# One more bank for the row maxima, and three banks shared by the scores and all other products

## The diff under test

Four banks hold the maxima, so the ring divides the 128 units evenly. Three banks hold the scores and all other products, which take them in turn, in the order in which TensorE issues them; the order is written down once, and each product waits for the reader of the product three places before it. The query and key projections come in eight pieces of 256 columns instead of four of 512. Some products move to other units, ScalarE's copies stand in the same unit as the product, and the logits are made in groups of 32 rows and copied out by ScalarE, where VectorE had read them from PSUM.

```diff
-RING = 3
+FRONT, MRING = 3, 4
...
+XT_AT, QK_AT, V_AT = (1, 5), (33, 35, 37, 40, 41, 43, 44, 48), (60, 68)
+OUT_AT, TOK_AT, LOGITS_AT, COUNT_AT, ROWS_AT = (13, 17), (20, 22), 36, 77, (74, 82)
+GATE_AT, CHOOSE_AT = 38, 44
...
+def front_order():
+    yield from (("xt", 0, 0), ("xt", 0, 1), ("wg", 0, 0))
+    yield from (("qk", 0, i) for i in range(2 * 4))
+    yield from (("v", 0, 0), ("v", 0, 1), ("m", 0, 0))
+    for b in range(B):
+        for u in range(SLOTS):
+            yield "score", b, u
+            if b < B - 1:
+                yield from (("xt", b + 1, i) for i, at in enumerate(XT_AT) if at == u)
+                yield from (("qk", b + 1, i) for i, at in enumerate(QK_AT) if at == u)
+                yield from (("v", b + 1, i) for i, at in enumerate(V_AT) if at == u)
...
+FRONT_BANK = {what: n % FRONT for n, what in enumerate(front_order())}
...
-        ps_score, ps_max = banks[:, 0:RING], banks[:, RING:2 * RING]
-        ps_pv, misc = banks[:, 6], banks[:, 7]
+        ps_max, ps_pv = banks[:, FRONT:FRONT + MRING], banks[:, FRONT + MRING]
+        def front(what, b, i=0):
+            return banks[:, 4] if b == B - 1 and what in LATE else banks[:, FRONT_BANK[what, b, i]]
...
             def copy_qk(b, i):
-                o, half = i // 2, i % 2
-                wait(act, qk_psum, 4 * b + i + 1)
+                o, quarter = i // 4, i % 4
+                wait(act, qk_psum, 8 * b + i + 1)
...
-                nc.scalar.activation(parts[:, o, 1, half * HALF:(half + 1) * HALF], misc[:, :],
-                                     ACT.Copy).then_inc(qk_copied, 1)
+                nc.scalar.activation(parts[:, o, 1, quarter * (HALF // 2):(quarter + 1) * (HALF // 2)],
+                                     front("qk", b, i)[:, 0:HALF // 2], ACT.Copy).then_inc(qk_copied, 1)
...
+            def copy_logits(b):
+                wait(act, lg_psum, b + 1)
+                wait(act, route_a, ROUTE_A * b)
+                nc.scalar.activation(gat[:, :, :], front("logits", b)[:, 0:TB * E].rearrange("p (j e) -> p j e", j=TB),
+                                     ACT.Copy).then_inc(lg_taken, 1)
...
-            freed = [None]
-            def misc_free(sem_, value):
-                if freed[0] is not None:
-                    pe.wait_ge(*freed[0])
-                freed[0] = (sem_, value)
+            freed = [None] * 8
+            def take(bank, sem_, value):
+                if freed[bank] is not None:
+                    wait(pe, *freed[bank])
+                freed[bank] = (sem_, value)
+            def take_front(what, b, i, sem_, value):
+                take(4 if b == B - 1 and what in LATE else FRONT_BANK[what, b, i], sem_, value)
+                return front(what, b, i)
...
-                wait(pe, max_taken, SLOTS * b + ring_free(m))
-                nc.tensor.matmul(ps_max[:, m % SLOTS % RING, :],
+                wait(pe, max_taken, SLOTS * b + m - MRING + 1)
+                nc.tensor.matmul(ps_max[:, m % MRING, :],
...
-                wait(pe, exp_done, SLOTS * b + ring_free(u))
-                nc.tensor.matmul(ps_score[:, u % RING, :], ks[rows_of, g, l, i * P:(i + 1) * P],
+                to = take_front("score", b, u, exp_done, SLOTS * b + u + 1)
+                nc.tensor.matmul(to, ks[rows_of, g, l, i * P:(i + 1) * P],
...
                 for j in range(TB):
-                    last = nc.tensor.matmul(misc_of(b)[:, j * E:(j + 1) * E], x1[:, j * P:(j + 1) * P], wg_c[:, :],
-                                            start=True, stop=True)
+                    for q in range(0, P, 32):
+                        last = nc.tensor.matmul(to[q:q + 32, j * E:(j + 1) * E], x1[:, j * P + q:j * P + q + 32],
+                                                wg_c[:, :], start=True, stop=True, skip_group_check=True)
```

More of the change, by code:

```diff
@@ L93, in wait_apart @@
         eng.sem_inc(passed, 1)
-def ring_free(n):
-    return n - RING + 1 if n % SLOTS >= SLOTS % RING else n - SLOTS % RING + 1
+XT_AT, QK_AT, V_AT = (1, 5), (33, 35, 37, 40, 41, 43, 44, 48), (60, 68)
+OUT_AT, TOK_AT, LOGITS_AT, COUNT_AT, ROWS_AT = (13, 17), (20, 22), 36, 77, (74, 82)
+GATE_AT, CHOOSE_AT = 38, 44
+assert SLOTS % MRING == 0
+def front_order():
[9 more added lines that the diff above has]
+                yield from (("v", b + 1, i) for i, at in enumerate(V_AT) if at == u)
+            if b > 0:
+                yield from (("out", b - 1, i) for i, at in enumerate(OUT_AT) if at == u)
+                yield from (("tok", b - 1, i) for i, at in enumerate(TOK_AT) if at == u)
+                if u == LOGITS_AT:
+                    yield "logits", b - 1, 0
+                if u == COUNT_AT:
+                    yield "counts", b - 1, 0
+            if u % UNITS == MSLOT and not (b == B - 1 and u > 96):
+                yield ("m", b, u // UNITS + 1) if u // UNITS + 1 < STAGES else ("m", b + 1, 0)
+LATE = ("out", "tok", "logits", "counts")
+FRONT_BANK = {what: n % FRONT for n, what in enumerate(front_order())}
 def norms_before(b, s):
@@ L300, in metaformer @@
         lg_taken = sem("lg_taken")
+        lg_scaled = sem("lg_scaled")
         gate_shifted = sem("gate_shifted")
@@ L817, in exp_unit @@
                     wait(act, pv_done, 32 * b + (u - PRING) // 4 + 1)
-                nc.scalar.activation(probs[:, u % PRING, :], ps_score[:, u % RING, :], ACT.Exp,
+                nc.scalar.activation(probs[:, u % PRING, :], front("score", b, u), ACT.Exp,
                                      scale=SCALE).then_inc(exp_done, 1)
@@ L824, in copy_xt @@
                 nc.scalar.activation(xt[:, 4 * half:4 * half + 4, :],
-                                     misc[:, :].rearrange("p (j c) -> p j c", j=4), ACT.Copy).then_inc(xt_copied, 1)
+                                     front("xt", b, half).rearrange("p (j c) -> p j c", j=4),
+                                     ACT.Copy).then_inc(xt_copied, 1)
             def copy_qk(b, i):
-                o, half = i // 2, i % 2
-                wait(act, qk_psum, 4 * b + i + 1)
+                o, quarter = i // 4, i % 4
+                wait(act, qk_psum, 8 * b + i + 1)
                 if i == 0:
@@ L842, in copy_v @@
                 nc.scalar.activation(v_st[:, 4 * half:4 * half + 4, :, :].rearrange("p j h d -> p j (h d)"),
-                                     misc[:, :].rearrange("p (j n) -> p j n", j=4), ACT.Copy).then_inc(v_copied, 1)
+                                     front("v", b, half).rearrange("p (j n) -> p j n", j=4),
+                                     ACT.Copy).then_inc(v_copied, 1)
             def copy_m(b, s):
@@ L855, in copy_tokens @@
                 nc.scalar.activation(tok[:, 4 * half:4 * half + 4, :],
-                                     misc_of(b)[:, :].rearrange("p (j c) -> p j c", j=4), ACT.Copy).then_inc(tok_copied, 1)
+                                     front("tok", b, half).rearrange("p (j c) -> p j c", j=4),
+                                     ACT.Copy).then_inc(tok_copied, 1)
+            def copy_logits(b):
[3 more added lines that the diff above has]
+                                     ACT.Copy).then_inc(lg_taken, 1)
             def gate_exponentials(b):
@@ L870, in copy_counts @@
                 wait(act, routed, b)
-                nc.scalar.activation(counts[:, :], misc_of(b)[:, 0:TB * 3 * E + 3 * E], ACT.Copy).then_inc(cs_taken, 1)
+                nc.scalar.activation(counts[:, :], front("counts", b)[:, 0:TB * 3 * E + 3 * E], ACT.Copy).then_inc(cs_taken, 1)
             copy_xt(0, 0)
             copy_xt(0, 1)
-            for i in range(4):
+            for i in range(8):
                 copy_qk(0, i)
@@ L884, in batch @@
                     if not last:
[L885 to L900, removed]
-                    if not first:
[L902 to L906, removed]
-                            gate_exponentials(b - 1)
[L908 to L912, removed]
+                        if u in XT_AT:
+                            copy_xt(b + 1, XT_AT.index(u))
+                        if u in QK_AT:
+                            copy_qk(b + 1, QK_AT.index(u))
+                        if u in V_AT:
+                            copy_v(b + 1, V_AT.index(u))
+                    if not first:
+                        if u in TOK_AT:
+                            copy_tokens(b - 1, TOK_AT.index(u))
+                        if u == LOGITS_AT:
+                            copy_logits(b - 1)
+                        if u == COUNT_AT:
+                            copy_counts(b - 1)
+                        if u == GATE_AT + 4:
+                            gate_exponentials(b - 1)
+                        if u in ROWS_AT:
+                            copy_rows(b - 1, ROWS_AT.index(u))
+                    if u % UNITS == MSLOT and not (last and u > 96):
                         copy_m(b, u // UNITS + 1)
@@ L950, in _ @@
                     copy_tokens(B - 1, i // 5)
+                if i == 8:
+                    copy_logits(B - 1)
                 if i == 22:
```

(110 more changed lines are left out.)

24 lines of the change are left out of this document (11 added, 13 removed).

## What the kernel has to compute

```python
x = x + attention(_ln_c(x))     # 16 images, C=128, 1024 tokens
t = _to_tokens(x)
t = t + experts(_ln_t(t))       # top-2 gating, 16 experts, 128 -> 512 -> 128
x = _from_tokens(t, x)

# attention
q, k, v = (einsum('btc,hcd->bhtd', xs, W) for W in (Wq, Wk, Wv))
att = softmax(einsum('bhtd,bhsd->bhts', q, k) / 4, axis=-1)
out = einsum('bhts,bhsd->bhtd', att, v)
out = heads_joined(out) @ Wproj + bproj
```

## Where the time went without the edit

| | before |
|---|---|
| median of three runs | 2324.8 us (2324.23 to 2328.28) |
| span of the profiled execution | 2326.0 us |
| TensorE, matmuls busy | 2117.5 us (91%) |
| VectorE busy | 1840.5 us (79%) |
| ScalarE busy | 1544.5 us (66%) |
| GpSimd busy | 1046.1 us (45%) |
| mean granted TensorE clock | 0.984 of full speed |
| reductions of the maxima (line 978) | 2048 of 678 ns, 1326.4 us |
| exponentials (line 818) | 2048 of 599 ns, 1114.7 us |

### Profiler output for the unedited kernel

One profiled execution on the slowest core, in us unless ns is written; L12 is line 12 of the kernel. 1 busy time (PEld: TensorE's weight loads), 2 busy tenths in 40 slices (PEclk: granted clock), 3 DMA queues, 4 the chain that ended last, 5 costly groups with the idle time before them and its releaser, 6 DMA issues. The chain is left out here.

```text
span 2326.0 us, 48689 instructions
## 1 busy us (share of the span) xinstructions
PE 2117.5 (91%) x14610; PEld 1160.1 (50%) x14610; DVE 1840.5 (79%) x4370; ACT 1544.5 (66%) x3153; POOL 1046.1 (45%) x1650
## 2 busy tenths in 40 slices
PE   6989999998999999999989999999888999999996
PEld 3333333333333333333333333333328999999996
DVE  6899989899899989899898999999954544445564
ACT  1677777777776777767676767777664666556553
POOL 3203444443434444444534445444344577645442
PEclk9999999999999999999999999999998999999997
DMA  4222223231323233231323332232233222222576
GB/s 123 47 41 57 57 56 69 42 71 35 68 47 65 49 67 61 49 74 35 68 39 64 55 63 58 56 59 43 61 118 112 72 71 82 89 65 70 155 241 184
DMA packets 135676, 170.79 MB, mean 73 GB/s; under 512 B 31568, under 2 KB 101592, under 8 KB 135414
## 3 DMA queue, kind: packets, MB, share of 16 engines
q1 hardware_dynamic: 118582, 134.25, 26.7%
q0 software_dynamic: 16896, 34.12, 4.2%
HBM read 64.86 MB, written 48.87 MB: 49 GB/s over the span
## 5 line engine op out<-in xcount | busy, mean ns | idle before, releaser
L978 DVE TENSOR_REDUCE sb_m_red<-banks 128x1 f32<-128x512 f32 x2048 | 1326.4, 678 | 154.6 <-PE banks L1491 153.1
L818 ACT ACTIVATE sb_arena_a<-banks 128x512 f32<-128x512 f32 x2048 | 1114.7, 599 | 444.3 <-PE banks L1515 421.2
L1491 PE MATMUL banks<-sb_arena_b 62*128 62x512 f32 x2048 | 815.2, 468 | 104.6 <-DVE sb_m_red L978 91.8
L1515 PE MATMUL banks<-sb_arena_b 64*128 64x512 f32 x2048 | 807.6, 463 | 7.1 <-ACT sb_arena_a L818 7.0
L1491 PEld LDWEIGHTS banks<-sb_arena_b 62*128 62x128 f32 x2048 | 347.6, 188 | 770.7 <-DVE sb_m_red L978 658.1
L1532 PE MATMUL banks<-sb_arena_a,sb_arena_d 128*32 128x512 f32 x4096 | 552.2, 611 | 6.5 <-ACT sb_arena_a L818 0.7
L747 POOL DMA_INDIRECT sorted_rows<-sb_rows,sb_place x256 | 251.4, 982 | 349.0 <-PE banks L1515 318.1
L791 POOL DMA_INDIRECT expert_out<-sb_arena_d x272 | 272.0, 1000 | 240.1 <-DVE sb_arena_d L1368 178.1
L1515 PEld LDWEIGHTS banks<-sb_arena_b 64*128 64x128 f32 x2048 | 338.4, 186 | 28.4 <-ACT sb_arena_a L818 28.0
L1657 PE MATMUL banks<-sb_arena_d,sb_arena_c 128*128 128x128 f32 x2176 | 290.8, 277 | 0.5 <-DVE sb_arena_c L1358 0.5
L1666 PE MATMUL banks<-sb_arena_c 128*128 128x128 f32 x2176 | 288.3, 276 | 0.0
(11 more groups left out here) (166 smaller groups left out, 1620.1 us busy)
## 6 DMA issues: line engine op xcount, KB each, us to landing
sb_arena_b<-sb_arena_c SPq DMA_DIRECT2D x768, 64.0 KB, 2.3
sb_arena_d<-sorted_rows SPq DMA_DIRECT2D x272, 66.0 KB
sb_x_in<-in_x_dram SPq DMA_DIRECT2D x16, 512.0 KB, 3.5
sb_res<-in_x_dram SPq DMA_DIRECT2D x16, 512.0 KB, 3.2
sb_x_all<-sb_res SPq DMA_DIRECT2D x16, 512.0 KB, 3.1
expert_out<-sb_arena_d POOLq DMA_INDIRECT x272
sorted_rows<-sb_rows,sb_place POOLq DMA_INDIRECT x256
sb_arena_a<-in_L_ffn_w_dram SPq DMA_DIRECT2D x4, 1024.0 KB, 7.1
```

The source lines that it names most:

```text
L818: nc.scalar.activation(probs[:, u % PRING, :], ps_score[:, u % RING, :], ACT.Exp, scale=SCALE).then_inc(exp_done, 1)
L978: nc.vector.tensor_reduce(out=m_red[:, s % 2, at:at + 1], in_=ps_max[:, m % SLOTS % RING, :], axis=AX.X, op=ALU.max).then_inc(max_taken, 1)
L1491: nc.tensor.matmul(ps_max[:, m % SLOTS % RING, :], qs[rows_of, g, l, half * HALF + t * P:half * HALF + (t + 1) * P], ks[rows_of, g, l, kh ...
L1515: nc.tensor.matmul(ps_score[:, u % RING, :], ks[rows_of, g, l, i * P:(i + 1) * P], qs[rows_of, g, l, half * HALF:(half + 1) * HALF], start ...
```

## Timing with the edit

The edit saved 2.5% of the run time.

The kernel after takes 2,267.2 us (median of four runs, 2,265.4 to 2,268.5) against 2,325.6 us before, a ratio of 0.9747 with a 95% interval of 0.9733 to 0.9761: 58.4 us faster. The prediction was 2,285 us, so the direction was right and the gain half as large again as forecast.

The account below looks back on a forecast made before the run. VectorE's reading of the maxima was taken to bound each attention round. Saving 3 us in some 15.3 rounds, 46 us, less some 6 us for new waits, from 2,325.6 us gave 2,285 us, range 2,250 to 2,328.

Parts of the forecast that it names:

- VectorE's idle time as the thing to win: In attention rounds, only VectorE's idle time before reductions waiting for TensorE can be won: 98.7 of 1,100 us, 9.5 a round.
- From 9.5 to about 6.5 us: VectorE's idle time in each attention round was expected to fall by 3 us, from 9.5 to about 6.5 us.
- the 3 us that were forecast: Idle time VectorE would lose in each of some 15.3 attention rounds, 46 us in all.
- Less some 6 us for new waits on the shared banks: In attention, scores after other products wait for banks that ScalarE or VectorE must empty: some 6 us off the gain.
- 46 less 6 us: Gain in attention: 3 us in each of some 15.3 rounds is 46 us, less some 6 us for new waits.
- Projections of 256 columns make the bursts shorter and so help: In attention rounds, projections of 256 columns make TensorE's bursts of 1.1 us about half as long.
- the extra copies on ScalarE: ScalarE gets four more copies and the logits, about 1.2 us a round, of its 28 us free.
- VectorE's own work stays: In attention rounds VectorE's own work does not change; it was busy 96.6 us in one round, 87 us in reductions.
- The stage of the experts does not change: The 700 us after attention were forecast to stay the same.
- The other side: TensorE stalls on ScalarE around 22 other products a round, 0.2 us each; round grows 4.4 less 3; 2,346 us; slower 0.19.

## Review

### Why the prediction was right in its direction and short in its size

**The main cause.** Most of the gain of 58.4 us comes because TensorE may run four maxima ahead of VectorE instead of three. With the fourth bank alone taken back the kernel took 2,310.1 us, 42.9 us more than the change; with all four banks in use but TensorE held to three ahead it took 2,308.2 us, 40.9 us more. So it is the depth of the queue, not the bank or the even ring. In the traces TensorE's waits for a free bank of the maxima fall from 58.6 to 14.1 us in 1,100, and VectorE's waits for maxima from 98.7 to 49.7. The 40.9 us are many short waits and one long one: held to three ahead, TensorE stood idle 1.75 us once a round, and in seven rounds its clock was half for about 4 us behind that. With the values' products back at units 51 and 54, in two runs without such an idle time, the fourth step was worth 29.6 us (2,305.9 us at three ahead, 2,276.3 at four with the addition of the bias in pieces). The other 17.7 us of the gain are there at three ahead already.

**VectorE's idle time as the thing to win: right.** The prediction took 9.5 us of idle time a round, all before a reduction that waits for TensorE, and held that a queue of three is too short for two engines that take turns in waiting. That is what the runs show.

**"From 9.5 to about 6.5 us" a round: too small a fall.** It fell to 4.6 us. With TensorE held to three ahead it was 7.3 us. So the fourth step took 2.7 us, near the 3 us that were forecast for it together with the shorter projections, and the other parts of the change took 2.2 us, for which nothing was forecast.

**"Less some 6 us for new waits on the shared banks": the term that made the sum short.** All the parts but the fourth step and the shorter projections were to cost 6 us; with TensorE held to three ahead they gained 17.7 us. The forecast was 46 less 6 us, the runs show 40.9 and 17.7. TensorE's new waits for the shared banks are 8.4 us in 1,100, and the waits behind the copies of the values and tokens that are gone were 20.4 us. What the shared banks cost or gain by themselves no run shows.

**Projections of 256 columns make the bursts shorter and so help: wrong.** With four projections of 512 columns, and all else of the change, the kernel took 2,255.9 us, 11.3 us less. A piece of 256 columns holds TensorE 0.63 us and a whole one of 512 columns 1.05 us, so eight pieces cost 0.84 us a round more than four (8 x 0.63 less 4 x 1.05), some 13 us in all. With three banks this was hidden (2,310.1 against 2,311.2 us); with four, TensorE is the busiest engine, and it is paid. The prediction priced the extra copies on ScalarE and not the extra time on TensorE. That the time came out inside the range in spite of this is in part luck: this loss stands against gains that were not forecast.

**What the prediction left out.** Two small parts of the change are worth much alone: in the kernel before, the logits in groups of 32 rows alone gained 22.5 us (they hold TensorE 0.67 us instead of 1.89), and the values moved to units 60 and 68 alone gained 21.2 us. They do not add up: with both, the shared banks and the pieces, at three ahead, the kernel took 2,308.2 us, 17.7 us less than before. Why they do not add up stays open; the stall below is a candidate.

**"VectorE's own work stays": wrong.** Its product in the divide has a mean of 836 ns instead of 429, as once a round it takes 2.0 us, until GpSimd's addition of the bias has ended. In the kernel after, TensorE gets past this with an idle time of 0.54 us, and its granted clock does not fall there. That is luck of the order: in its last round the addition stopped another product of VectorE for 2.33 us, TensorE stood idle 2.35 us, and its clock was half from 1,616 to 1,619 us. With the values back at units 51 and 54 such a stop came in nearly every round: TensorE stood idle 1.84 us, its clock was half for the 6 us behind, and the time was 2,326.9 us, all of the gain lost. With the addition cut into eight pieces there the time was 2,276.3 us.

**The stage of the experts does not change: right**, 539.0 us before and 538.8 us after.

**The other side** was named as stalls at the 22 other products of a round, at 2,346 us. None of the runs came there; the way in which the gain can in truth be lost is the stall on VectorE with the half clock behind it.

### What to carry to other kernels

When two engines show idle time that is put down to each other, and both are busy over 90%, count how far the producer may run ahead: one step more was worth 41 us here (30 us where no long stall was in play), and holding the producer back by one step in the same buffers shows it without moving anything else. Split a burst only where the engine that makes it has time to spare, since two halves cost more than the whole (0.63 us each against 1.05 us here). And look at the longest single wait as well as at the sum: one stall of 2 us in a round, at the wrong place, and the half clock behind it cost 50 us in sixteen rounds.

### What the runs showed of the hardware that was not expected

- TensorE's granted clock fell to half (1.2 of 2.4 GHz) for 3 to 8 us inside the rounds. In the kernel after held to three ahead it fell behind an idle time of 1.75 us in seven rounds (0.50 from 433 to 436 us), but not behind the same idle time at 327 and 640 us. With the values back it fell behind an idle time of 1.84 us (0.50 to 0.55 from 430 to 437 us) in nearly every round. In the kernel before it fell behind sixteen matmuls of 16 columns in 1.89 us, in which the profile shows no idle time at all, in six rounds of fifteen. It did not fall in the rounds of the kernel after in which TensorE stood idle 0.54 us behind the same stall. What decides it these runs do not show.
- A product of 128 x 8 elements on VectorE, 0.16 us in the kernel after, took 1.81 us with the values back, while GpSimd added 128 x 1,024 elements, and ended when the addition ended (428.36 + 1.81 = 430.17 us, and 427.79 + 2.36 = 430.15 us).
- The logits' matmuls of 16 columns, with weights of 32 columns in four groups, are four times as many (64 in the trace for 16) and take 0.67 us where the whole ones took 1.89 us.
